# Layer 1's values made behind the first attention and kept in DRAM; chunk 2 prepared in earlier slots of layer 1

## The diff under test

Layer 1's values for chunks 0 and 1 are projected ahead of layer 0's experts into the two value buffers. Those of chunks 2 to 7 are projected there too, put into the room of the last three experts' raw weights, stored in DRAM and fetched one chunk at a time in slots 16k+3; the last three experts' weights are loaded after the stores. In layer 1 the slots with value projections and additions fall away. Chunk 2's keys are fetched in slot 1 instead of 24, its rows are brought and added sooner, its statistics and norm come three slots sooner and its first query part one slot sooner; chunk 3's gathers start two slots and chunk 4's one slot sooner. GpSimd's layer norm takes the mean and the root directly, as VectorE's does, which saves two small operations for each chunk. Two constants and their load move by some slots, and one key split of the first attention's tail moves from offset 8 to 19.

```diff
-MID1 = dict(..., k_fetch=24,
-            stat=15, power=15, norm=17, turn=18, turned=19, bias=30,
-            q_project=21, q_take=22, q_part0=23, q_left0=23, q_part1=24, q_left1=24, q_out=(24, 25, 26), q_fetch=28)
+MID1 = dict(..., k_fetch=1,
+            stat=12, power=12, norm=14, turn=18, turned=19, bias=30,
+            q_project=21, q_take=22, q_part0=22, q_left0=23, q_part1=24, q_left1=24, q_out=(24, 25, 26), q_fetch=28)
 def bring_slot(i):
-    return {8: 0, 9: 7, 10: 9, 11: 11}[i] if c == 2 else {3: 13, 4: 21, 5: 29, 6: 37, 7: 52}[c] + 2 * b
+    return {8: 0, 9: 2, 10: 4, 11: 7}[i] if c == 2 else {3: 11, 4: 20, 5: 29, 6: 37, 7: 52}[c] + 2 * b
 def add_y_slot(i):
-        return {6: 6, 7: 6, 8: 11, 9: 13, 10: 14, 11: 15, 12: 21, ...
+        return {6: 6, 7: 6, 8: 7, 9: 8, 10: 9, 11: 11, 12: 21, ...
-SPLIT_KEYS_AT = {5: (0, 1), 8: (2,), 19: (3, 4, 5)}
+SPLIT_KEYS_AT = {5: (0, 1), 19: (2, 3, 4, 5)}
+VALUES = NCH - 2
+LATE_E = E - VALUES // 2
...
+    def value_rows(m):
+        e_ = LATE_E + m // 2
+        return w2[0:S2, e_].rearrange("p q d -> p (q d)") if m % 2 else w1[0:S2, e_, :]
+    VALUE_BANKS = (3, 5, 0, 1, 2, 3)
...
 # TensorE
+        def project_values(m):
+            c, bank = m + 2, ps[:, VALUE_BANKS[m], :]
+            on.wait_ge(o_T, B)
+            on.wait_ge(key_proj, KEYS)
+            on.wait_ge(val_done, m - len(set(VALUE_BANKS)) + 1)
+            for b in range(CB):
+                ins = pe.matmul(bank[0:S2, b * D:(b + 1) * D], ctxT[:, (c * CB + b) * S2:(c * CB + b + 1) * S2], wv[:, 1, :], start=True, stop=True)
+            ins.then_inc(val_mm, 1)
-                if s % 16 == 15 and s // 16 + 1 < NCH:
+                if l == 0 and s % 16 == 15 and s // 16 + 1 < NCH:
                     project_v(l * NCH + s // 16 + 1)
-            on.wait_ge(key_proj, KEYS)
+            on.wait_ge(val_done, VALUES)
         def experts0():
             project_v(NCH)
+            project_v(NCH + 1)
+            for m in range(VALUES):
+                project_values(m)
 # VectorE
+        def take_values(m):
+            on.wait_ge(val_mm, m + 1)
+            on.wait_ge(x_new, NCH)
+            dve.tensor_tensor(value_rows(m)..., ps[0:S2, VALUE_BANKS[m], :]..., bv[0:S2, 1:2, :]..., ALU.add).then_inc(val_done, 1)
-            if 0 < s < 16 * NCH and s % 16 == 0:
+            if l == 0 and 0 < s < 16 * NCH and s % 16 == 0:
                 take_v(l * NCH + s // 16)
         def experts0():
             take_v(NCH)
             split_low0(0)
+            take_v(NCH + 1)
+            for m in range(VALUES):
+                take_values(m)
 # GpSimd
-            pool.tensor_tensor(r, t_, y, ALU.mult).then_inc(rstd, 1)
-            on.wait_ge(rstd, 6 * m + 4)
-            pool.tensor_scalar(t_, m_v[:, :, 0], -1.0, None, ALU.mult).then_inc(rstd, 1)
-            on.wait_ge(rstd, 6 * m + 5)
-            pool.tensor_tensor(m_r, t_, r, ALU.mult).then_inc(rstd, 1)
+            pool.tensor_tensor(r, t_, y, ALU.mult).then_inc(rstd, 3)
-                pool.tensor_scalar(xn[:, slot, b, :], x[:, c * CB + b, :], r_s[:, 2, b:b + 1], r_s[:, 3, b:b + 1], ALU.mult, ALU.add).then_inc(ln_norm[who], 1)
+                pool.tensor_scalar(xn[:, slot, b, :], x[:, c * CB + b, :], mv[:, who, b, 0:1], r_s[:, 2, b:b + 1], ALU.subtract, ALU.mult).then_inc(ln_norm[who], 1)
 # SyncE
         def load_experts(k):
-            lo, hi = ((0, 1), (1, 3), (3, E))[k]
+            lo, hi = ((0, 1), (1, 3), (3, LATE_E), (LATE_E, E))[k]
             on.wait_ge(x_new, NCH)
+            if hi > LATE_E:
+                on.wait_ge(val_out, 16 * VALUES)
+        def values_out(m):
+            on.wait_ge(val_done, m + 1)
+            sp.dma_start(v_dram[m + 2], value_rows(m)).then_inc(val_out, 16)
+        def fetch_values(c):
+            on.wait_ge(val_out, 16 * VALUES)
+            on.wait_ge(v_spread, CB * (NCH + c - 1))
+            sp.dma_start(v_rows[:, c % 2], v_dram[c]...).then_inc(val_in[c % 2], 16)
+            if l == 1 and s % 16 == 3 and 2 <= s // 16 + 1 < NCH:
+                fetch_values(s // 16 + 1)
             e_fetch(0)
             e_fetch(1)
+            for m in range(VALUES):
+                values_out(m)
             for n in range(NJ):
                 if n + 2 < NJ:
                     e_fetch(n + 2)
+                if n == 0:
+                    load_experts(3)
```

More of the change, by code:

```diff
@@ L152 @@
              q_project=14, q_take=15, q_part0=15, q_left0=15, q_part1=16, q_left1=16, q_out=(15, 16, 17), q_fetch=18)
-MID1 = dict(k_project=6, k_take=7, k_part0=8, k_left0=9, k_part1=9, k_left1=10, k_out=(10, 12, 14), k_fetch=24,
-            stat=15, power=15, norm=17, turn=18, turned=19, bias=30,
-            q_project=21, q_take=22, q_part0=23, q_left0=23, q_part1=24, q_left1=24, q_out=(24, 25, 26), q_fetch=28)
+MID1 = dict(k_project=6, k_take=7, k_part0=8, k_left0=9, k_part1=9, k_left1=10, k_out=(10, 12, 14), k_fetch=1,
+            stat=12, power=12, norm=14, turn=18, turned=19, bias=30,
+            q_project=21, q_take=22, q_part0=22, q_left0=23, q_part1=24, q_left1=24, q_out=(24, 25, 26), q_fetch=28)
 FAR1 = dict(k_project=23, k_take=24, k_part0=25, k_left0=26, k_part1=26, k_left1=27, k_out=(28, 30, 32), k_fetch=36,
@@ L190, in add_y_slot @@
     if c < 6:
-        return {6: 6, 7: 6, 8: 11, 9: 13, 10: 14, 11: 15, 12: 21, 13: 22, 14: 23, 15: 24, 16: 29, 17: 30, 18: 31, 19: 32,
+        return {6: 6, 7: 6, 8: 7, 9: 8, 10: 9, 11: 11, 12: 21, 13: 22, 14: 23, 15: 24, 16: 29, 17: 30, 18: 31, 19: 32,
                 20: 38, 21: 39, 22: 40, 23: 41}[i]
@@ L381, in flamingo @@
     atts = (att0, att1)
-    q_dram, k_dram = (scratch[n] for n in ("q", "k"))
+    q_dram, k_dram, v_dram = (scratch[n] for n in ("q", "k", "v"))
+    def value_rows(m):
+        e_ = LATE_E + m // 2
+        return w2[0:S2, e_].rearrange("p q d -> p (q d)") if m % 2 else w1[0:S2, e_, :]
     S_BANKS, T_BANKS, BANK_AV = (0, 1, 2), (3, 4), 5
@@ L402, in flamingo @@
     inverse, inv_spread, inv_T, inv_rows, v_spread, av, o_T, mm_o, x_new = sem("inverse"), sem("spread_inv"), sem("inv_T"), sem("inv_rows"), sem("spread_v"), sem("av"), sem("o_T"), sem("out_project"), sem("x_new")
+    val_mm, val_done, val_out, val_in = sem("val_mm"), sem("val_rows"), sem("val_out"), sems("val_in", 2)
     mm_gate, mm_rank, rt, r_exp, zeroed, zeroed_y, scatter = sem("gate_mm"), sem("rank_mm"), sem("r_step"), sem("r_exp"), sem("zero_slots"), sem("zero_y"), sems("scatter", 2)
-    ld_w2, ld_e, e_in, e_T, e_T_high, e_T_low = sem("ld_w2"), sems("ld_e", 3), sems("xe_in", RING_J), sem("e_T"), sem("e_T_high"), sem("e_T_low")
+    ld_w2, ld_e, e_in, e_T, e_T_high, e_T_low = sem("ld_w2"), sems("ld_e", 4), sems("xe_in", RING_J), sem("e_T"), sem("e_T_high"), sem("e_T_low")
     e_w, e_up, e_gelu, e_down, e_y, y_out = sem("e_w"), sem("e_up"), sem("e_gelu"), sem("e_down"), sem("e_y"), sems("y_out", RING_J)
@@ L1034, in take_v @@
                               bv[0:S2, l:l + 1, :].broadcast_to([S2, CB, D]), ALU.add).then_inc(v_done, 1)
+        def take_values(m):
+            on.wait_ge(val_mm, m + 1)
+            on.wait_ge(x_new, NCH)
+            dve.tensor_tensor(value_rows(m).rearrange("p (b d) -> p b d", b=CB), ps[0:S2, VALUE_BANKS[m], :].rearrange("p (b d) -> p b d", b=CB),
+                              bv[0:S2, 1:2, :].broadcast_to([S2, CB, D]), ALU.add).then_inc(val_done, 1)
         def maxima(l, i, r):
@@ L1263, in behind @@
                     add_y(i)
-            if l == 1 and s == 36:
+            if l == 1 and s == 37:
                 scale_bo1()
@@ L1336, in split_low0 @@
             e_ = JOBS[n][0]
-            on.wait_ge(ld_e[0 if e_ == 0 else 1 if e_ < 3 else 2], 32)
+            on.wait_ge(ld_e[0 if e_ == 0 else 1 if e_ < 3 else 2 if e_ < LATE_E else 3], 32)
             on.wait_ge(e_up, NC0 * (n - 1))
@@ L1480, in powers @@
                 return
-            y, t_, r, m_r = (r_s[:, j, :] for j in range(4))
+            y, t_, r = (r_s[:, j, :] for j in range(3))
             on.wait_ge(power, 2 * m + 2)
@@ L1510, in spread_v @@
             dst, v = vx[:, i % 2, :], v_rows[:, c % 2, b, :]
-            on.wait_ge(v_done, l * NCH + c + 1)
+            if l == 0 or c < 2:
+                on.wait_ge(v_done, l * NCH + c + 1)
+            else:
+                on.wait_ge(val_in[c % 2], 16 * (c // 2))
             on.wait_ge(spread0, 1)
@@ L1736, in load_experts @@
         def load_experts(k):
-            lo, hi = ((0, 1), (1, 3), (3, E))[k]
+            lo, hi = ((0, 1), (1, 3), (3, LATE_E), (LATE_E, E))[k]
             on.wait_ge(x_new, NCH)
+            if hi > LATE_E:
+                on.wait_ge(val_out, 16 * VALUES)
             sp.dma_start(w1[:, lo:hi], t["w1"][:, lo:hi]).then_inc(ld_e[k], 16)
             sp.dma_start(w2[:, lo:hi], t["w2"][:, lo:hi]).then_inc(ld_e[k], 16)
+        def values_out(m):
[4 more added lines that the diff above has]
+            on.wait_ge(v_spread, CB * (NCH + c - 1))
```

(6 more changed lines are left out.)

## The computation

```python
# x (32,128,128), ctx (32,120,128), 16 heads of 8
x = x + tanh(g_xattn[0]) * xattn0(layernorm(x), ctx, ctx, group, mask0, ...)
x = x + tanh(g_ffn[0])   * moe0(layernorm(x), ...)      # 8 experts, top 2, capacity 1008, 128-512-128
x = x + tanh(g_xattn[1]) * xattn1(layernorm(x), ctx, ctx, mask1, ...)
x = x + tanh(g_ffn[1])   * moe1(layernorm(x), ...)      # 8 experts, dense, top-2 weights

def xattn1(q, k, v, mask, w_q, b_q, w_k, b_k, w_v, b_v, w_o, b_o):
    qp, kp, vp = heads(q @ w_q.T + b_q), heads(k @ w_k.T + b_k), heads(v @ w_v.T + b_v)
    s = where(mask, NEG, einsum('bhqd,bhkd->bhqk', qp, kp) / sqrt(8))
    o = einsum('bhqk,bhkd->bhqd', softmax(s), vp)
    return merge(o) @ w_o.T + b_o
```

## The kernel as it stood

| | before |
|---|---|
| median of three runs | 927.14 us (925.79 to 927.31) |
| profiled execution, time | 929.24 us |
| profiled execution, span | 927.4 us |
| granted TensorE clock, mean | 0.945 |
| busy: TensorE | 788.1 us (85%) |
| busy: VectorE | 689.2 us (74%) |
| busy: ScalarE | 609.2 us (66%) |
| busy: GpSimd | 546.6 us (59%) |

### One profiled run, no edit

The page is one execution under the profiler, slowest core; times in us unless marked ns, Lnnn a source line. Parts: engine busy times, 40 slices in busy tenths (PEclk is TensorE's granted clock), DMA queues, the critical chain, the costliest instruction groups (busy, mean ns, idle before and its releaser), DMA issues.

```text
span 927.4 us, 20429 instructions
## 1 busy us (share of the span) xinstructions
PE 788.1 (85%) x6554; PEld 620.3 (67%) x6554; DVE 689.2 (74%) x1980; ACT 609.2 (66%) x2582; POOL 546.6 (59%) x798
## 2 busy tenths in 40 slices
PE   2698999888974799998877788888978889999996
PEld 1466666666752799987555556656756768888885
DVE  5698899999977234454989799999887666666664
ACT  2498899889843354434976779889997444444442
POOL 6266578888577002030658887475324867777775
PEclk9799999999986799999987889999999999999998
DMA  6999975576239333225428366545200000000000
GB/s 166 244 262 236 262 251 142 122 172 153 60 80 322 120 118 86 81 75 121 86 64 161 97 125 138 145 107 138 49 14 23 24 23 24 24 23 13 12 1 23
DMA packets 85139, 101.68 MB, mean 110 GB/s; under 512 B 8448, under 2 KB 70853, under 8 KB 84360
## 3 DMA queue, kind: packets, MB, share of 16 engines
q1 hardware_dynamic: 80936, 92.13, 38.7%
q0 software_dynamic: 4096, 8.25, 3.6%
HBM read 63.32 MB, written 45.99 MB: 118 GB/s over the span
## 4 chain that ended last, share of the span: by engine, by line
PE 41%; DVE 26%; ACT 15%; issue 9%; POOL 7%; DMA 1%; SPq 0%; POOLq 0%; DVEq 0%; ACTq 0%
ACT exp L856 12%; PE psum L699 7%; DVE shift L1041 6%; PE psum L739 6%; PE psum L741 5%; PE psum L740 5%; DVE exp_T L1051 2%; DVE ln_stats L1023 2%; PE psum L687 2%; DVE exp_T L1053 2%; PE psum L582 2%; PE psum L689 2%; PE psum L688 2%; POOL got_rows L1587 2%; PE psum L569 1%
## 5 line engine op out<-in xcount | busy, mean ns | idle before, releaser
L856 ACT ACTIVATE exp<-psum,shift 128x120 f32<-128x120 f32 x1024 | 367.0, 438 | 73.2 <-DVE shift L1041 72.6
L856 ACT ACTIVATION_READ_ACCUMULATOR exp<-psum,shift 128x1 f32 x1024 | 274.5, 283 | 0.0
L569 PE MATMUL psum<-ident,exp 128*120 128x128 f32 x1024 | 162.9, 283 | 32.9 <-DVE exp_T L1053 18.0
L1041 DVE TENSOR_REDUCE shift<-psum 128x4 f32<-128x480 f32 x256 | 165.5, 647 | 28.5 <-PE psum L560 27.5
L1422 DVE SCALAR_TENSOR_TENSOR q_operand<-psum,comb,q_operand 128x256 f32<-128x256 f32 x256 | 111.5, 479 | 73.6 <-ACT q_operand L988 73.6
L1657 POOL TENSOR_TENSOR q_operand<-q_operand 128x512 f32<-128x512 f32 x96 | 126.4, 1316 | 58.7 <-DVE q_operand L1422 53.4
L569 PEld LDWEIGHTS psum<-ident,exp 128*120 128x120 f32 x1024 | 117.7, 141 | 52.7 <-DVE exp_T L1053 23.5
L988 ACT ACTIVATE q_operand<-psum 128x512 f32<-128x512 f32 x128 | 76.2, 599 | 114.7 <-PE psum L741 114.6
L1587 POOL DMA_INDIRECT got_rows<-scratch_y,slot_get x64 | 67.0, 1047 | 124.2 <-DMA scratch_y<-y_rows 107.8
L557 PE MATMUL psum<-neg_rows,const_bf 128*128 128x480 bf16 x256 | 97.9, 383 | 38.9 <-ACT exp L856 31.3
L560 PE MATMUL psum<-k_operand,q_operand 128*128 128x240 bf16 x512 | 97.3, 273 | 0.0
(11 more groups left out here) (175 smaller groups left out, 1673.0 us busy)
## 6 DMA issues: line engine op xcount, KB each, us to landing
k_operand<-scratch_k SPq DMA_DIRECT2D x32, 360.0 KB, 6.5
q_operand<-scratch_q SPq DMA_DIRECT2D x30, 384.0 KB, 6.6
scratch_q<-parts SPq DMA_DIRECT2D x15, 384.0 KB
scratch_k<-parts SPq DMA_DIRECT2D x14, 360.0 KB, 4.6
scratch_xe<-in_zero_rows SPq DMA_DIRECT2D x8, 512.0 KB, 8.0
scratch_y<-in_zero_rows SPq DMA_DIRECT2D x8, 512.0 KB, 7.0
scratch_q<-parts SPq DMA_DIRECT2D x15, 256.0 KB
scratch_k<-parts SPq DMA_DIRECT2D x14, 240.0 KB, 4.6
```

The source lines that it names most:

```text
L569: ins = pe.transpose(ps[0:S2, T_BANKS[G % 2], u * S:(u + 1) * S], atts[l].expS[:, G % RING_E, u, :], ident[:, :])
L856: ins = act.activation(atts[l].expS[:, G % RING_E, u, :], ps[:, S_BANKS[G % 3], u * S2:(u + 1) * S2], ACT.Exp, bias=atts[l].shift[:, i % 2 ...
L1041: dve.tensor_reduce(atts[l].shift[:, i % 2, 4 * r:4 * r + 4], ps[:, S_BANKS[G % 3], 0:4 * S2].rearrange("p (h k) -> p h k", h=4), AX_X, AL ...
```

## Measured

New time over old: 1.0098, so slower.

| | before | after |
|---|---|---|
| median | 926.03 us (925.04 to 927.31, 10 runs) | 936.10 us (930.95 to 937.54, 9 runs) |
| ratio to before | 1 | 1.0098 (95% interval 1.0081 to 1.0115) |
| profiled execution, time | 929.24 us | 934.56 us |
| profiled execution, span | 927.4 us | 932.8 us |
| one 128x128 normalise on GpSimd, median | 452 ns | 788 ns |

The kernel became 1.0% slower. (The ratio is worked out over all the runs and is not the quotient of the two medians.) The profiled execution of before is about 3 us longer than the median of before, and that of after shorter than the median of after, so the two traces show 5.4 us of the 10.

A forecast was written before the change was run, and what follows sets the result against it. Layer 1's attention was taken as bound by a chain of waits between ScalarE's exponentials, VectorE and TensorE, stalling ahead of that on chunk preparation. Sum: 927.1 - 2.5 - 2.5 - 4 + 2 = 920.1 us; predicted 920, range 912 to 928.

The forecast's parts named there:

- two small operations fewer per root: GpSimd's layer norm: freer GpSimd, with chunk 2's first query part one slot sooner, returns 2 to 3 us at slot 32.
- 4 us for seven projections and seven additions: Layer 1's attention: value work leaving VectorE and TensorE credited about half of 12 us, less overlap: 4 us.
- the hole before the experts: Before layer 0's experts: additions (4.8 us) and projections (7.3 us) fit; first expert pass at most 1 us later.
- TensorE's granted clock: At the first expert pass: clock, 0.50 there, might rise earlier and let the pass begin sooner; no size given.
- 5 us returned by chunk 2's earlier preparation: Layer 1's attention: two terms of 2.5 us, for rows and statistics three slots forward and for slot 32.
- 2 us charged: Layer 1's start: ten gathers, not six, move chunk 1's power step from 448.78 to near 453; cost 2 us.
- the key fetch was not what chunk 2 waited for: Layer 1, slot 32: chunk 2's key fetch, issued at 485.21, had long landed; no time credited or charged.
- a pile-up of gathers, value fetches and the early key fetch: Layer 1, slots 7 to 12: they collide, VectorE stalls 4 to 5 us, about 930 us; slower 0.10.

## Afterwards

### Why the prediction was wrong

Forecast were 920 us and a faster kernel; it took 936.10 us against 926.03, ratio 1.0098 (1.0081 to 1.0115).

**The main cause: GpSimd's normalise with a subtraction.** The prediction counted the layer norm's edit as a gain, "two small operations fewer per root", and took the normalise itself to cost what it had cost. That step failed. `tensor_scalar` over 128x128 on GpSimd went from a median of 452 to 788 ns when multiply-then-add became subtract-then-multiply: 96 of them add 32 us to GpSimd, while the two operations saved on each of 24 roots give back about 11 us of busy time (254 and 200 ns each). GpSimd also spreads each batch row's values, in order behind the normalises; where two chunks are normalised together the spread came 3.1 us later, TensorE waited 2.33 us and VectorE 4.09 us. With this edit alone, on the kernel before, the kernel took 934.42 us, ratio 1.0098 (1.0079 to 1.0117), as much as the whole change. With it alone undone the changed kernel took 930.31 us, 1.0044 (1.0027 to 1.0061). The two effects, 8.3 and 5.8 us, are not equal, so the parts don't add up exactly; why is not shown. That the slow part is the subtraction, and not the tile that the mean is read from or the order of operations, was shown row by row: 0.81 to 0.82 us for three forms that subtract, 0.43 us for adding a negated mean. Much of the damage lies where the prediction never looked. With the edit alone layer 0's attention reached its last batch row 5.3 us later (272.54 against 267.23 us), of which 2.2 us were left at the first row of layer 1 (447.84 against 445.63); layer 1's attention took 1.1 us more (257.37 against 256.24) and the stretch behind it 1.4 us more (223.6 against 222.2). That makes 4.7 of the 8.3 us; the traced execution of the kernel before was itself 3 us slower than its median.

The Trainium skill, GPSIMD Engine Reference, section Engine selection, sends an elementwise addition, multiplication or maximum on a tile to VectorE, and puts GpSimd at about half its speed with two inputs and roughly at the same rate with one. For this form, with one tile as input, the traces agree with the choice of engine and not with the rate: VectorE's subtract-then-multiply of 128x128 rows took a median of 343 ns, GpSimd's 788, and GpSimd's multiply-then-add 452.

**The values.** The forecast credited 4 us for seven projections and seven additions that leave layer 1's attention, about half of their 12 us of work. With the values part alone the stretch from the first to the last batch row of that attention took 255.17 us in place of 256.24, a gain of 1.07 us. That term was oversized by four times. By the ninth batch row, with the first two of the seven projections and additions gone, 0.81 us had been gained, so the other five returned 0.3 us together; what covered them was not measured. The next step, that the hole before the experts takes the work, was right: the last addition ended at 304.06 and the first expert rows were taken at 307.28 (307.47 before). TensorE's granted clock rose earlier, as hoped (0.89 of full speed from 292 to 305 us, 0.63 before), but it was back at 0.50 from 304 to 312 us, when the first expert rows were turned, as before. But the hole was examined for engines and not for the DMA queues. Six stores of 245 KB went out ahead of the third job's rows, and the three late experts' weights, for which SyncE first waited until the stores had landed, ahead of the fourth job's. The expert stage grew from 130.4 to 133.2 us. The values part alone took 929.07 us, ratio 1.0033 (1.0020 to 1.0046). With the same traffic spread over six jobs it took 926.66 us, ratio 1.0013 (0.9999 to 1.0027), and the stage 130.7 us.

**Chunk 2's slots.** Forecast were 5 us returned by chunk 2's earlier preparation, and 2 us charged because GpSimd issues ten gathers, not six, ahead of chunk 1's root. TensorE's 3.33 us of waiting before it turns chunk 2's rows is gone, but GpSimd still stood for that chunk's statistics (6.21 us, 5.60 before), and the rows were turned no sooner (476.05 us, 471.99 before, with layer 1's first row 2.5 us later): TensorE itself came to them later. Both sums were too small, and they cancel. Compare two kernels that both have the new values and GpSimd's old normalise: from the first to the third batch row of layer 1 the one with the old slots took 15.12 us, the one with the new slots 21.05 us, so the early slots, gathers and key fetch cost 5.9 us, not 2. From the third to the ninth row the new slots took 51.67 us in place of 58.32, so 6.7 us came back. Over the whole attention the two took 255.06 and 255.17 us. About 1.9 us of the 5.9 are the early fetch of chunk 2's keys: with it the gathers of chunk 1's rows landed after 6.5 to 8.8 us (2.5 to 2.7 before), and VectorE stood 3.81 us for them. With that fetch alone back in slot 24 this wait was gone, another of 1.56 us appeared behind it, and the first to the third row took 19.34 in place of 21.24 us; the kernel took 934.58 us, ratio 1.0083 (1.0064 to 1.0103), which can't be told from the whole change. The other 4 us are about the whole delay of chunk 1's root behind the ten gathers (forecast 4.2 us; measured from layer 1's first row, it began 4.7 us later), of which the prediction had charged half; no run isolates it. The prediction said that the key fetch was not what chunk 2 waited for, which is right, and charged nothing for moving it, which is not.

The Trainium skill, DMA: Bandwidth & Descriptors, section Issuing engines are not separate DMA queues, says that transfers started by different engines run on the same 16 DMA engines and interleave. The gathers, issued by GpSimd, and the key fetch, issued by SyncE, agree with it by those landing times.

**The way to the other side.** The prediction named a pile-up of gathers, value fetches and the early key fetch as the way to a slower kernel. The stall of 4 us was there, and of about the size named, but it came ahead of any value fetch, about half of it was paid back, and it isn't what made the kernel slower: removing it left the kernel at 934.58 us. What remains open is how the 4 us that stay without GpSimd's new form divide: the values' part alone measures 3 us, and the rest, about 1 us for the slots, is within the intervals. In the one trace of each the expert stage, which the slots don't touch, differs by more than that (135.4 us against 133.2).

### What to carry to other kernels

An edit that saves instructions can cost more than it saves if it changes the operations inside a frequent one: look the new form up in a trace on the same engine, and if it isn't there, run it, before counting the saving. On an engine that works in order, price a slower instruction by what stands behind it, here the value spread that TensorE waits for. A long wait seen in a trace is not its price: here about half of a 3.8 us stall was given back within two batch rows. When work or traffic is moved into a hole, check the hole on the DMA queues too, and put bulk stores and loads behind the small transfers that the next stage waits for, a piece at a time.

### What the runs showed of the hardware

On GpSimd a two-operation `tensor_scalar` over 128x128 f32 with per-partition operands took 0.43 to 0.45 us as multiply-add or as add-multiply, and 0.79 to 0.82 us with a subtraction in either place. Subtraction as such wasn't slow there: a `tensor_tensor` subtraction over 128x512 had a mean of 1161 ns, an addition of the same size 1270 ns. The fast form with the negated mean would need one small operation (about 0.23 us) per chunk; a kernel that uses it for all rows wasn't tried.

A gather of 128 rows took a median of 2.6 us to land in the kernel before, and 6.5 to 8.8 us when 720 KB of key operands (two transfers of 360 KB) had been asked for at about the same time.
